# Involution with accumulating DMAs: another split of the tap sums over VectorE, GpSimd, TensorE and ScalarE

**Trace summary.** The page is one execution under the profiler, slowest core; times in us unless marked ns, Lnnn a source line. Parts: engine busy times, 40 slices in busy tenths (PEclk is TensorE's granted clock), DMA queues, the critical chain, the costliest instruction groups (busy, mean ns, idle before and its releaser), DMA issues.

```text
span 786.0 us, 15108 instructions; the slowest of 8 cores (782.9 to 786.0 us)
## 1 busy us (share of the span) xinstructions
PE 698.5 (89%) x5624; PEld 576.2 (73%) x5624; DVE 666.9 (85%) x937; ACT 546.0 (69%) x1126; POOL 465.4 (59%) x272
## 2 busy tenths in 40 slices
PE   1005899999999999999986999999999999999997
PEld 0003699999999999999874777777777677777775
DVE  5777799999999999999989999999997455555555
ACT  0001477777777777777755888787877999999995
POOL 0500599999999999999963344334441445444543
PEclk9656999999999999999999999999999999999999
DMA  8991000000000000000007788778778455655663
GB/s 234 312 316 72 1 3 1 1 2 1 2 2 1 2 1 1 2 2 2 1 6 156 182 176 185 184 188 177 181 182 187 142 193 202 214 189 193 210 208 114
DMA packets 109679, 86.96 MB, mean 111 GB/s; under 512 B 70692, under 2 KB 87976, under 8 KB 109608
## 3 DMA queue, kind: packets, MB, share of 16 engines
q1 hardware_dynamic: 109608, 86.01, 40.1%
HBM read 35.39 MB, written 33.82 MB: 88 GB/s over the span
## 4 chain that ended last, share of the span: by engine, by line
PE 62%; DVE 22%; issue 6%; SPq 4%; DMA 4%; ACT 1%; DVEq 1%; POOL 1%; POOLq 0%; ACTq 0%
PE ps L1312 17%; PE ps L1435 10%; PE ps L1280 8%; PE ps L1484 7%; DVE arena L1064 5%; PE ps L1306 5%; DVE ps L1071 5%; DVE arena L1043 4%; PE ps L1227 4%; DMA X<-x_in 4%; SPq L367 4%; PE ps L1265 3%; PE ps L1496 3%; DVE arena L1055 3%; DVE arena L953 2%
## 5 line engine op out<-in xcount | busy, mean ns | idle before, releaser
L953 DVE TENSOR_TENSOR arena<-ps,arena 128x1536 f32<-128x1536 f32 (+1 forms) x192 | 291.5, 1566 | 4.3 <-PE ps L1306 3.9
L446 POOL TENSOR_TENSOR place<-arena 128x1536 f32<-128x1536 f32 x32 | 110.8, 3463 | 56.1 <-DVE arena L953 56.1
L459 POOL TENSOR_TENSOR arena<-arena 128x512 f16<-128x512 f32 x64 | 74.3, 1162 | 117.1 <-DVE arena L1055 117.1
L469 POOL TENSOR_TENSOR arena<-arena 128x512 f32<-128x512 f32 x64 | 81.3, 1270 | 98.6 <-ACT arena L710 98.6
L1312 PE MATMUL ps<-consts,arena 128*128 128x128 f32 x912 | 115.8, 275 | 1.4 <-DVE arena L953 1.0
L1312 PEld LDWEIGHTS ps<-consts,arena 128*128 128x128 f32 x912 | 100.8, 140 | 14.6 <-ACT X L582 10.8
L446 POOL TENSOR_TENSOR arena<-arena 128x1536 f32<-128x1536 f32 x31 | 107.7, 3474 | 5.7 <-DVE arena L953 5.5
L1415 PE MATMUL ps<-arena 128*128 128x258 f16 x768 | 96.0, 274 | 6.9 <-DVE arena L1077 1.2
L1404 PE MATMUL ps<-wk_parts,arena 128*128 128x256 f16 x768 | 94.2, 272 | 4.7 <-POOL arena L459 4.6
L1415 PEld LDWEIGHTS ps<-arena 128*128 128x128 f16 x768 | 69.0, 96 | 33.7 <-DVE arena L1077 23.0
L1435 PE MATMUL ps<-arena,place 128*128 128x512 f16 x384 | 88.4, 379 | 0.0
(11 more groups left out here) (167 smaller groups left out, 1349.2 us busy)
## 6 DMA issues: line engine op xcount, KB each, us to landing
x_store<-arena SPq DMA_DIRECT2D x64, 256.0 KB, 2.5
arena<-x_store SPq DMA_DIRECT2D x64, 256.0 KB, 2.9
out_dram<-X SPq DMA_DIRECT2D x31, 512.0 KB, 3.0
X<-x_in SPq DMA_DIRECT2D x13, 1024.0 KB, 25.7
X<-x_in SPq DMA_DIRECT2D x6, 512.0 KB, 16.6
arena<-arena SPq DMA_TRANSPOSE x64, 3.1
consts<-consts_in SPq DMA_DIRECT2D x1, 616.0 KB
out_dram<-X SPq DMA_DIRECT2D x2, 256.0 KB, 2.1
```

The lines of the kernel that those rows point to most:

```text
L446: nc.gpsimd.tensor_tensor(total, prod[:, rows, 0:KW, :], prod[:, rows, 2 * KW:TAPS, :], ALU.add).then_inc(sum_two, 1)
L459: nc.gpsimd.tensor_tensor(x_parts[:, u % X_SLOTS, 1, :, :, :].rearrange("p t h m -> p (t h m)"), xs[:, u % 2, :, :, :].rearrange("p t h m ...
L469: nc.gpsimd.tensor_tensor(q_sb[:, par, h, :], q_sb[:, par, h, :], q_act[:, par, h, :], ALU.add).then_inc(q_ready, 1)
L953: return nc.vector.tensor_tensor(prod[:, r:r + 2, tap:tap + taps, :].rearrange("p r k (g c) -> p r k g c", c=GC), tap_weights(pair)[:, h, ...
```

**Timings so far.**

| what | value |
|---|---|
| measured time, median of 3 runs | 787.38 us (786.86 to 788.15) |
| profiled execution | 787.96 us, span of its slowest core 786.0 us |
| VectorE busy over the span | 666.9 us (85%) |
| TensorE busy over the span | 698.5 us (89%) |
| ScalarE busy over the span | 546.0 us (69%) |
| GpSimd busy over the span | 465.4 us (59%) |
| DMA in the involution's middle | 1% of 16 engines busy, 1 GB/s |
| store of 512 KB, issue to landing (median) | 3.0 us |
| store of 256 KB, issue to landing (median) | 2.1 us |

**Computes.**

```python
def conv(x, w1, b1, wd, bd, w2, b2):            # involution; x = group norm of the input
    y = einsum('oc,bchw->bohw', w1, x) + b1     # 256 -> 64 channels
    y = depthwise3x3(y, wd) + bd
    w = einsum('oc,bchw->bohw', w2, y) + b2     # 64 -> 9 taps x 16 groups, for every pixel
    out = 0
    for kh in range(3):
        for kw in range(3):                     # each tap weight serves 16 channels of its group
            out += xp[:, :, :, kh:kh+H, kw:kw+W] * w[:, :, kh, kw][:, :, None]
    return out

x = x + conv(gn(x), ...)                        # layer 0: the stage that is changed
x = x + linear_attention(gn(x), Wq, Wk, Wv)     # layer 1
```

**Change tried.**

- The products of the row above are written straight into one of three buffers of sums (before: two buffers, filled by GpSimd). VectorE's four instructions of a pair are now two side taps, one tap above, two taps above, three taps below.
- ScalarE copies the middle tap weights from PSUM to SBUF (64 values per partition), and GpSimd multiplies the middle tap from there.
- GpSimd adds the first side tap to the first sum, and for the first pair of a step also the second side tap to the second sum (three adds of 512 elements a step). It then issues a DMA that adds the three taps of the row below onto the three sums in SBUF (768 KB a pair).
- TensorE turns four sets of the first pair of a step and five of the second (nine a step, before ten).
- The bias of the tap weights is computed once on TensorE and kept in SBUF; ScalarE writes it into PSUM ahead of each pair's weight matmuls, which add to it.
- The orders of ScalarE and TensorE within a step are new. The last two pairs are gathered from all nine products, or from sums that no DMA adds to, into two banks that are free by then.

```diff
+SUM_BUFS = 3
+END_BANKS = (2, 3)
-        sums = [place[:, :].rearrange("p (s k c) -> p s k c", s=2, k=KW), prod[:, 2:BR, 2 * KW:TAPS, :]]
+        sums = [prod[:, 2:BR, 0:KW, :], place[:, :].rearrange("p (s k c) -> p s k c", s=2, k=KW), prod[:, 0:2, 0:KW, :]]
...
 GpSimd
-                    pool.wait_ge(mult_two, 2 * s + pair + 1)
-                    if pair == 0 and s > 0:
-                        pool.wait_ge(inv_ready, BR * (s - 1) + 2)
-                    nc.gpsimd.tensor_tensor(total, prod[:, rows, 0:KW, :], prod[:, rows, 2 * KW:TAPS, :], ALU.add).then_inc(sum_two, 1)
-                    pool.wait_ge(mult_done, 2 * s + pair + 1)
-                    pool.wait_ge(sum_two, 2 * s + pair + 1)
-                    nc.gpsimd.tensor_tensor(total[:, :, 0, :], total[:, :, 0, :], prod[:, rows, KW, :], ALU.add).then_inc(sum_done, 1)
+                def multiply_middle(q):
+                    pool.wait_ge(mid_copied, q + 1)
+                    pool.wait_ge(xt_evac, q + 1)
+                    if q >= 2:
+                        pool.wait_ge(last_used, q - 1)
+                    here, r = q % 4 * 2, q % 2 * 2
+                    nc.gpsimd.tensor_tensor(halves_first(prod[:, r:r + 2, 2 * KW - 1, :]),
+                                            w_mid[:, q % 2, :, :, :].unsqueeze(4).to_broadcast([P, 2, 2, GROUPS, GC // 2]),
+                                            halves_first(ring[:, here:here + 2, :]), ALU.mult).then_inc(mid_done, 1)
+                def add_products(q):
+                    r, total = q % 2 * 2, sums[q % SUM_BUFS]
+                    pool.wait_ge(mult_side, q + 1)
+                    ins = nc.gpsimd.tensor_tensor(total[:, :, 0, :], total[:, :, 0, :], prod[:, r:r + 2, KW, :], ALU.add)
+                    if q % 2 == 0:
+                        pool.wait_ge(mult_above, q + 1)
+                        ins = nc.gpsimd.tensor_tensor(total[:, :, 1, :], total[:, :, 1, :], prod[:, r:r + 2, KW + 1, :], ALU.add)
+                    ins.then_inc(add_done, 1)
+                    pool.wait_ge(mult_done, q + 1)
+                    pool.wait_ge(add_done, q + 1)
+                    nc.gpsimd.dma_start(total.rearrange("p r k c -> p r (k c)"), prod[:, r:r + 2, 2 * KW:TAPS, :].rearrange("p r k c -> p r (k c)"),
+                                        accum_op=ALU.add).then_inc(sum_landed[q % SUM_BUFS], 16)
+                for q in range(PAIRS - 2):
+                    multiply_middle(q)
+                    add_products(q)
+                multiply_middle(PAIRS - 2)
+                multiply_middle(PAIRS - 1)
...
 ScalarE
+            def middle_out(q):
+                act.wait_ge(w_ready, q + 1)
+                if q >= 2:
+                    act.wait_ge(mid_done, q - 1)
+                nc.scalar.copy(w_mid[:, q % 2, :, :, :], middle_weights(q % 2)).then_inc(mid_copied, 1)
+            def set_bias(q):
+                act.wait_ge(bias_kept, 1)
+                act.wait_ge(mult_done, q - 1)
+                act.wait_ge(mid_copied, q - 1)
+                nc.scalar.copy(tap_weights(q % 2), b2_all[:, :, :].unsqueeze(2).to_broadcast([P, TAP_ROWS, 2, KW_W])).then_inc(bias_set, 1)
...
                 def step(s, par):
+                    if s == 0:
+                        middle_out(0)
+                        keep_bias()
+                    if s > 0:
+                        set_bias(2 * s + 1)
+                    if s > 1:
+                        add_mean(s - 2, 1)
+                    if s >= 0:
+                        middle_out(2 * s + 1)
                     if ahead(s, 1):
                         y_high_out(s + 1)
-                        if s >= 0:
-                            y_low_out(s + 1)
+                    if ahead(s, 1) and s >= 0:
+                        xt_out(s + 1, 1 - par, 0)
+                    if ahead(s, 1) and s >= 0:
+                        y_low_out(s + 1)
...
                     if ahead(s, 1):
-                        xt_out(s + 1, 1 - par, 0)
+                        set_bias(2 * s + 2)
                     if s > 0:
-                        add_mean(s - 1, 1)
+                        add_mean(s - 1, 0)
+                    if s > 1:
+                        sum_x1(s - 2)
                     if ahead(s, 1):
                         y2_out(s + 1, 1 - par)
+                        xt_out(s + 1, 1 - par, 1)
+                        middle_out(2 * s + 2)
                     if ahead(s, 3):
                         normalise(s + 3, 1 - par)
...
 VectorE
+                    def sides():
+                        if q >= 2:
+                            dve.wait_ge(add_done, q - 1)
+                            if pair == 1:
+                                dve.wait_ge(last_used, q - 1)
+                        return multiply(prod[:, r:r + 2, KW:2 * KW - 1, :], KW - 1, 2, here)
+                    def wait_total():
+                        if q >= SUM_BUFS:
+                            dve.wait_ge(inv_ready, 2 * (q - 2))
...
+                    def below():
+                        if q >= 2:
+                            dve.wait_ge(sum_landed[(q - 2) % SUM_BUFS], 16 * ((q - 2) // SUM_BUFS + 1))
...
+                    sides()
+                    wait_total()
+                    multiply(total[:, :, 0:1, :], 1, 0, above).then_inc(mult_side, 1)
+                    multiply(total[:, :, 1:KW, :], 2, 0, above, first=1).then_inc(mult_above, 1)
+                    below().then_inc(mult_done, 1)
...
 TensorE, tap weights of a pair
-                    mm(both, inside_bf[:, :], b2_parts[:, :].rearrange("p (h n) -> p h n", h=TAP_ROWS).unsqueeze(2).to_broadcast([BIAS_ROWS, TAP_ROWS, 2, KW_W]),
-                       start=True, stop=False)
+                    if s == 0:
...
+                    else:
+                        pe.wait_ge(bias_set, 2 * s + pair - 1)
...
 TensorE, a step
                     if nxt:
                         y_of(s + 1)
+                        fill(s + 1, 1 - par, 0)
                     if before:
-                        gather_last(s - 1, 1 - par, 2)
-                        gather_last(s - 1, 1 - par, 3)
...
+                        gather_direct(2 * s - 1)
+                    if not nxt:
+                        last_step(2 * s)
+                        return
+                    y_rest(s + 1)
                     if before:
-                        gather(s - 1, 1 - par, 2)
-                        gather(s - 1, 1 - par, 3)
...
+                        gather_sum(2 * s - 2)
+                    depthwise(s + 1, 1 - par)
+                    fill(s + 1, 1 - par, 1)
+                    gather_direct(2 * s)
+                    weights(s + 1, 1 - par, 0)
+                    if before:
+                        gather_sum(2 * s - 1)
```

More of the change, by code:

```diff
@@ L151, in two_block_kernel @@
         neg_ident = sb("neg_ident", [P, P], FP16)
-        ident_half = sb("ident_half", [P, P], FP16)
         wd_parts = sb("wd_parts", [P, 2, 4 * KW])
         wd_high = sb("wd_high", [P, 4 * KW], FP16)
-        diagonals = sb("diagonals", [P, CR])
         y2 = sb("y2", [P, 2, 2, PADW])
         b2_mid = sb("b2_mid", [1, 2, GROUPS])
+        w_mid = sb("w_mid", [P, 2, 2, 2, GROUPS])
+        b2_all = sb("b2_all", [P, TAP_ROWS, KW_W])
         gn_std = sb("gn_std", [P, 2])
@@ L220, in two_block_kernel @@
         part_mid = piece(CH)[0:EDGES, :].bitcast(BF16)[:, 0:CH]
+        diagonals = piece(CR)
         at[0] = 0
@@ L272, in two_block_kernel @@
         w_ready = sem("w_ready")
-        mult_two = sem("mult_two")
+        bias_mm = sem("bias_mm")
+        bias_kept = sem("bias_kept")
+        bias_set = sem("bias_set")
+        mid_copied = sem("mid_copied")
+        mid_done = sem("mid_done")
+        mult_side = sem("mult_side")
+        mult_above = sem("mult_above")
         mult_done = sem("mult_done")
-        sum_two = sem("sum_two")
-        sum_done = sem("sum_done")
+        add_done = sem("add_done")
+        sum_landed = [sem(f"sum_landed{n}") for n in range(SUM_BUFS)]
+        end_side = sem("end_side")
         end_first = sem("end_first")
-        end_middle = sem("end_middle")
+        end_gathered = sem("end_gathered")
         edge_clear = sem("edge_clear")
@@ L436, in involution @@
             def involution():
-                def add_products(s, pair):
-                    rows, total = slice(2 * pair, 2 * pair + 2), sums[pair]
-                    pool.wait_ge(mult_two, 2 * s + pair + 1)
-                    if pair == 0 and s > 0:
-                        pool.wait_ge(inv_ready, BR * (s - 1) + 2)
-                    nc.gpsimd.tensor_tensor(total, prod[:, rows, 0:KW, :], prod[:, rows, 2 * KW:TAPS, :], ALU.add).then_inc(sum_two, 1)
-                    pool.wait_ge(mult_done, 2 * s + pair + 1)
-                    pool.wait_ge(sum_two, 2 * s + pair + 1)
-                    nc.gpsimd.tensor_tensor(total[:, :, 0, :], total[:, :, 0, :], prod[:, rows, KW, :], ALU.add).then_inc(sum_done, 1)
@@ L452, in involution @@
```

(148 more changed lines are left out.)

21 lines of the change are left out of this document (4 added, 17 removed).

**Predicted.** The prediction took the full VectorE and TensorE to bound the involution step, 9.55 us with some waits, before 10.16: 0.6 us over 30 steps is 18 us, less about 1 us for the start, giving 770 us (757 to 792).

**Outcome.** Change in run time: +3.7%.

The kernel with the change takes 817.19 us (median of ten runs) against 788.27 us in the same set of runs: slower by a ratio of 1.0368 (95% interval 1.0356 to 1.0380), some 29 us.

A forecast was written before the change was run, and what follows sets the result against it.

The forecast's parts named there:

- Both full engines shrink: Involution step: a gain needs VectorE and TensorE both to shrink; from 10.16 us, VectorE to 9.1 us, TensorE to about 9.4.
- ScalarE has room: ScalarE in an involution step: 7.4 us of work, with two bias writes and two copies added, comes to about 9.0 us.
- GpSimd had room too: GpSimd per step: five passes, 6.4 us, plus two DMA issues; room if an issue stays under 1.4 us.
- ScalarE's order matters: ScalarE from a pair's bias write to its middle copy: 5 us against VectorE's 4.5 us pair, so VectorE waits some tenths.
- The way to the other side: Accumulating DMA lands after 9 us, VectorE's next product write waits, steps grow to 10.8 us: 807 us; slower given 0.25.
- the forecast gain: Involution steps: 9.55 us instead of 10.16, so 0.6 us over 30 steps is 18 us.
- a new start: Start of the kernel: about 1 us taken off the 18 us gain of the steps.

**Why the prediction was wrong.**

The prediction was a gain of 17 us (770 us); the change cost 29 us.

**The main cause.** The change turned the step into a ring in which TensorE and ScalarE work one after the other. ScalarE's write of the bias for the second (odd) pair of a step stood behind its normalise of later rows, the normalise stood behind the copy of the first (even) pair's middle weights, and TensorE's odd weight matmuls waited for the write. So every step of 11.08 us (10.16 before) held, in series, 5.76 us of TensorE, 4.76 us of ScalarE and 0.54 us of gaps, while no engine was busy for more than 89% of the time. Moving that one write ahead of the normalise, with all the work of the change left as it is, brought the step to 10.19 us and the time to 791.8 us (ratio to the kernel before 1.0069 instead of 1.0368). Putting the bias back on TensorE did the same: 10.20 us. So the place of the write costs 0.9 us of a step, and not the half microsecond of ScalarE's work.

**Point by point.**

- *Both full engines shrink.* That held. Before, TensorE and VectorE were full. In the change VectorE's two pairs took 4.62 and 4.81 us, 9.4 us a step where 9.1 was forecast. TensorE was forecast at 9.4 us a step. With the bias on TensorE and ScalarE's square sum (of a finished block, for the second norm) moved ahead of the first y output, the step came to 10.01 us with TensorE in nearly all of the chain. Without the two bias matmuls of 0.16 us and 0.27 us for a wait on that output, 9.4 us are left, an estimate from that trace, so this term was about right. The Trainium skill's SBUF — State Buffer, in "Who interferes with whom", says that a VectorE instruction with at most one SBUF input, outside the two-port modes, does not contend with GpSimd; by it the new split should leave VectorE's multiplies, with their weights in PSUM, at their length, and the trace agrees: the multiply of 1536 elements took 1747 ns, before 1745 ns.
- *ScalarE has room.* Its sizes were right: 481 ns for a bias write (0.5 forecast), 212 ns for a middle copy (0.3), 77% of 11.08 = 8.6 us of work a step (9.0). GpSimd had room too, at 76% busy, though its multiply took 1524 ns where 1276 was forecast; an issue took 1.2 us, under the 1.4 that was allowed.
- *ScalarE's order matters.* The step that failed. The prediction saw the order, summed the chain from the even pair's bias write to its middle copy to 5 us (the trace has 297.33 to 302.35 us, 5.0), held it against one pair of VectorE (4.5 us), and concluded that VectorE would wait for some tenths in a step. VectorE waits 0.8 us ahead of both pairs, 1.65 us a step, and the step is 11.08 us, not 9.55. What was not done is to follow the chain until it closes: from the middle copy through the normalise and the other pair's bias write to TensorE, through TensorE's queue to the turns of a sum, by the add of the mean back to ScalarE's square sum and y2 (the output of the depthwise product), and through the next even weight matmuls to the middle copy. The length of a loop that closes in one step is a floor for the step, whatever the busy share of its engines is; here it was 11.08 us.
- *The way to the other side.* The prediction saw a chance of one in four for slower, by an accumulating DMA that takes 9 us to land. It lands in 6.8 us, and nobody in the ring waits for it: with a quarter of the bytes it landed in 3.5 us and the step stayed at 11.08 us. So the direction was that of the rival, by another mechanism. The Trainium skill's DMA: Bandwidth & Descriptors, in "Anatomy of one DMA — SWDGE (gpsimd) path", fits a DMA issued by GpSimd as 2.0 us plus bytes at 436 GB/s, an estimate of 3.8 us for 768 KB; the measured landing of the accumulating one was 6.8 us, and that decides.
- *Where the forecast gain went.* Undoing the bias's place gives back 0.9 us a step, but the step only comes to what it was before. The other 0.6 us of the forecast is still held by the same ring without the odd weight matmuls in it (10.19 us): normalise, y, turns, mean, square sum, y2. With the square sum moved too, another loop with ScalarE in it takes over at 10.31 us, longer than with the bias write moved alone. Only the kernel with the bias on TensorE and the square sum moved got under the old step, at 10.01 us, and its one run took 785.66 us against 786.79 us.

**The rest of the 29 us.** The steps cost 26 us. The prediction took off 1 us for a new start, where the first product came at 83.1 us, before 83.4, and it had no term for the end. The end of the stage costs 2.8 us more: from VectorE's last product to the shift of the second norm 9.8 us, before 7.05 us. 1.7 us of it is VectorE's wait for ScalarE's last square sums, which the change moved back by a block (the kernel after, then the kernel before):

```profile
438.86 0.22 DVE L1110 TENSOR_REDUCE x_before<-stats 128x2 f32<-128x64 f32 x1 [2.80 <-ACT unread L652]
```
```profile
410.70 0.22 DVE L1017 TENSOR_REDUCE x_before<-stats 128x2 f32<-128x64 f32 x1 [1.07 <-ACT unread L596]
```

The rest is mostly a wait of 0.5 us for TensorE's last turns and one of 0.4 us later in the norm, neither of which the kernel before has. This price of the end was read from the two traces and not tried by itself. The wait for the square sums remains in the kernel with only the bias write moved, at 2.80 us, which accounts for part of its 0.7% over the kernel before.

**What to carry to other kernels.**

When two engines are full and a change hands some of their work to a third, sum the work per engine, and then also walk the new waits as a loop: start at one instruction, go to what releases it, follow the in-order queues, and stop when the same instruction of the step before is reached. If the loop crosses between two engines, its length is a floor for the step even where each engine has room. An instruction that another engine waits for belongs ahead of long work in its queue that nobody needs yet; when one such place is mended, look for the next loop before counting on the gain, as slack that is read at the long step shrinks with it.

**What the runs showed of the hardware that was not expected.**

- An accumulating DMA between places in SBUF, 768 KB, landed in 6.8 us from its issue (median; 6.4 us where the sums lie in another buffer), 192 KB in 3.5 us; GpSimd was held 1.2 us by the issue in both. Two of the large ones a step kept the 16 DMA engines busy for 80% of 11.08 us, 8.9 us. If that time cannot shrink, the traffic is a floor of its own not far below the forecast of 9.55 us; this is an estimate, as no run got down to it.
- GpSimd's multiply with a broadcast weight took 1524 ns for 512 elements, its plain add of 512 elements 1293 ns in the same stage. In the kernel with only the bias write moved, the first of the adds took 1511 ns; what lengthened it was not tried.
